# A quantised feed-forward block behind attention: turns by DMA, a ring of three units, and work moved between VectorE, ScalarE and GpSimd

## What was changed

Row tiles of groups 1 to 3 and the down weights are turned by DMA, straight from one SBUF tile to another; TensorE turns the first four row tiles only. Gate, up and SiLU have three buffers; the PSUM for TensorE's turns is the third buffer of gate and up. The hidden whole numbers have three buffers too. The maxima are taken over up to four units in one instruction. ScalarE converts 12 of 16 hidden tiles to bfloat16, VectorE the others (0, 5, 10, 15) and also rounds tile 0. VectorE adds the residual. The rounding of the down weights stands at other units, and ScalarE starts with one SiLU on a single column.

```diff
--- before.py
+++ after.py
...
 X_AT = {m: NI * (m // TPG - 1) + 2 * (m % TPG) for m in range(TPG, NRT)}
-D_AT = dict(enumerate((18, 20, 27, 29)))
+D_AT = dict(enumerate((8, 19, 30, 34)))
 SCALE_AT = 41
-TURNS = [(-1, "x", m) for m in range(TPG)] + sorted(
-    [(X_AT[m] + 2, "x", m) for m in X_AT] + [(D_AT[C - 1] + 3 + i, "d", i) for i in range(NI)])
+HR = 3
+GUR = 3
+TOP_SPANS = [(g, i0, i1) for g in range(RG) for i0, i1 in (((0, 4), (4, 8), (8, NI)) if g < RG - 1 else ((0, 4), (4, 8), (8, 10), (10, NI)))]
+LATE_TURNS = [(kind, k) for _, kind, k in sorted([(X_AT[m], "x", m) for m in X_AT] + [(D_AT[r] + 2, "d", r) for r in D_AT])]
+WHOLE_BY_DVE = (0, 5, 10, 15)
...
         wd_t = sb("wd_t", [P, NI, D], BF16)
-        h_int = sb("h_int", [P, 2, NI, QT], BF16)
-        silu = sb("silu", [P, 2, GR], F32)
+        h_int = sb("h_int", [P, HR, NI, QT], BF16)
+        silu = sb("silu", [P, GUR, GR], F32)
         ones = sb("ones", [P, P], F32)
...
         hx_scale = sb("hx_scale", [P, 2 * NI], F32)
-        h_top = sb("h_top", [P, UNITS], F32)
+        h_top = sb("h_top", [P, len(TOP_SPANS)], F32)
         tops = sb("tops", [P, 1], F32)
...
-        wt = ctx.enter_context(nc.psum_tensor("wt", [P, 2, 2 * 512], BF16))
-        gu = ctx.enter_context(nc.psum_tensor("gu", [P, 4, 512], F32))
+        gu = ctx.enter_context(nc.psum_tensor("gu", [P, 2, GUR, 512], F32))
+        wt = gu[:, :, GUR - 1, :].bitcast(BF16)
         dn = ctx.enter_context(nc.psum_tensor("dn", [P, 2, 512], F32))
-        names = ("consts chain wa_loaded wb_loaded d_loaded x2_loaded "
+        names = ("consts chain hx_ready wa_loaded wb_loaded d_loaded x2_loaded "
                  "top_spread tops_shared a_inv_ready x_rounded x_clipped x_whole d_inv_ready d_rounded d_whole turned copied "
-                 "gate_full up_full silu_done h_done h_rounded h_clipped h_whole diag_ready d_scale_full down_full down_free "
-                 "out_ready stored0 stored1")
+                 "x_turned0 x_turned1 d_turned gate_full up_full silu_done h_done h_rounded h_clipped h_whole_a h_whole_v "
+                 "diag_ready d_scale_full down_full down_free out_ready stored0 stored1")
         S = {n: sem("f_" + n) for n in names.split()}
...
             return hidden[:, TPG * g:TPG * (g + 1), i, :]
+        def turned_rows(m):
+            if m < TPG:
+                return S["turned"], m + 1
+            return S[f"x_turned{m % 2}"], 16 * ((m - TPG) // 2 + 1)
+        def whole_tile(m):
+            own = [k for k in range(m + 1) if (k in WHOLE_BY_DVE) == (m in WHOLE_BY_DVE)]
+            return S["h_whole_v" if m in WHOLE_BY_DVE else "h_whole_a"], len(own)
...
                 sp.dma_start(d_raw, w_down.rearrange("(r p) n -> p r n", p=P)).then_inc(S["d_loaded"], 16)
-                for g in range(2, RG):
-                    sp.wait_ge(S["x_whole"], TPG * (g - 1))
-                    if g == RG - 1:
-                        sp.wait_ge(done["xn_stored"], 16 * B)
-                    load_group(nc, sp, t["rows"], done, xn_dram, g)
-                sp.wait_ge(S["d_whole"], C)
+                sp.wait_ge(S["x_whole"], TPG)
+                load_group(nc, sp, t["rows"], done, xn_dram, 2)
+                for kind, k in LATE_TURNS:
+                    if kind == "x":
+                        sp.wait_ge(S["x_whole"], k + 1)
+                        sp.dma_start_transpose(xq_t[:, :, k * QT:(k + 1) * QT], x_int[q, k % 2, :]).then_inc(S[f"x_turned{k % 2}"], 16)
+                        if k == 2 * TPG - 1:
+                            sp.wait_ge(done["xn_stored"], 16 * B)
+                            load_group(nc, sp, t["rows"], done, xn_dram, RG - 1)
+                    else:
+                        sp.wait_ge(S["d_whole"], k + 1)
+                        if k:
+                            sp.wait_ge(S["d_turned"], 16 * k)
+                        sp.dma_start_transpose(wd_t[:, :, k * P:(k + 1) * P], d_int[:, k, :]).then_inc(S["d_turned"], 16)
                 sp.wait_ge(done["x2_stored"], 16 * B)
...
                 nc.gpsimd.memset(neg_magic[:], -MAGIC).then_inc(S["consts"], 1)
-                pool.wait_ge(S["x2_loaded"], 16)
-                for n in range(NRT):
-                    pool.wait_ge(S["down_free"], n + 2)
-                    nc.gpsimd.tensor_tensor(o_rows[q, n % 2, :], o_rows[q, n % 2, :], x2[q, n, :], ALU.add).then_inc(S["out_ready"], 1)
...
             def _(pe):
-                def turn(n):
-                    _, kind, m = TURNS[n]
-                    if n >= 2:
-                        pe.wait_ge(S["copied"], n - 1)
-                    if kind == "x":
-                        pe.wait_ge(S["x_whole"], m + 1)
-                        for k in range(C):
-                            ins = nc.tensor.transpose(wt[:, n % 2, k * QT:(k + 1) * QT], x_int[q, m % 2, k * P:(k + 1) * P],
-                                                      identb[q, q])
-                    else:
-                        pe.wait_ge(S["d_whole"], C)
-                        for r in range(C):
-                            ins = nc.tensor.transpose(wt[:, n % 2, r * P:(r + 1) * P], d_int[:, r, m * P:(m + 1) * P], identb[:])
+                def turn_first(m):
+                    if m >= 2:
+                        pe.wait_ge(S["copied"], m - 1)
+                    pe.wait_ge(S["x_whole"], m + 1)
+                    for k in range(C):
+                        ins = nc.tensor.transpose(wt[:, m % 2, k * QT:(k + 1) * QT], x_int[q, m % 2, k * P:(k + 1) * P], identb[q, q])
                     ins.then_inc(S["turned"], 1)
...
                 share_top(0)
-                for n in range(TPG):
-                    turn(n)
+                for m in range(TPG):
+                    turn_first(m)
+                pe.wait_ge(S["copied"], TPG)
                 for n in range(UNITS):
                     g, i = divmod(n, NI)
-                    if i == 0:
-                        m = TPG * (g + 1) - 1
-                        pe.wait_ge(S["copied"], [u[1:] for u in TURNS].index(("x", m)) + 1)
+                    if g and i == 0:
+                        for m in range(TPG * (g + 1) - 2, TPG * (g + 1)):
+                            pe.wait_ge(*turned_rows(m))
                     if n == 0:
...
                         pe.wait_ge(S["wb_loaded"], 32)
-                    if n >= 2:
-                        pe.wait_ge(S["h_done"], n - 1)
+                    if n >= GUR:
+                        pe.wait_ge(S["h_done"], n - GUR + 1)
                     for a, s in ((0, "gate_full"), (1, "up_full")):
                         for c in range(C):
-                            ins = nc.tensor.matmul(gu[:, 2 * a + n % 2, 0:GR], wgu_t[:, a, i, c * P:(c + 1) * P],
+                            ins = nc.tensor.matmul(gu[:, a, n % GUR, 0:GR], wgu_t[:, a, i, c * P:(c + 1) * P],
                                                    xq_t[:, c, g * GR:(g + 1) * GR], start=(c == 0), stop=(c == C - 1))
                         ins.then_inc(S[s], 1)
-                    for k, u in enumerate(TURNS):
-                        if u[0] == n:
-                            turn(k)
                     if n == SCALE_AT:
...
                 pe.wait_ge(S["down_free"], 1)
-                pe.wait_ge(S["copied"], len(TURNS))
+                pe.wait_ge(S["d_turned"], 16 * C)
                 for n in range(NRT):
-                    pe.wait_ge(S["h_whole"], n + 1)
+                    pe.wait_ge(*whole_tile(n))
                     if n >= 2:
...
                     for i in range(NI):
-                        ins = nc.tensor.matmul(dn[q, n % 2, :], h_int[:, n % 2, i, :], wd_t[:, i, :],
+                        ins = nc.tensor.matmul(dn[q, n % 2, :], h_int[:, n % HR, i, :], wd_t[:, i, :],
                                                start=(i == 0), stop=(i == NI - 1))
...
-                def copy_turned(n):
-                    _, kind, m = TURNS[n]
-                    act.wait_ge(S["turned"], n + 1)
-                    if kind == "x":
-                        ins = nc.scalar.activation(xq_t[:, :, m * QT:(m + 1) * QT],
-                                                   wt[:, n % 2, 0:C * QT].rearrange("p (c m) -> p c m", c=C), ACT.Copy)
-                    else:
-                        ins = nc.scalar.activation(wd_t[:, m, :], wt[:, n % 2, 0:D], ACT.Copy)
-                    ins.then_inc(S["copied"], 1)
+                def copy_turned(m):
+                    act.wait_ge(S["turned"], m + 1)
+                    nc.scalar.activation(xq_t[:, :, m * QT:(m + 1) * QT],
+                                         wt[:, m % 2, 0:C * QT].rearrange("p (c m) -> p c m", c=C), ACT.Copy).then_inc(S["copied"], 1)
+                nc.scalar.activation(silu[:, 0, 0:1], magic[:], ACT.Silu)
                 act.wait_ge(S["a_inv_ready"], 1)
...
                 copy_turned(TPG - 1)
+                act.wait_ge(S["consts"], 1)
+                act.wait_ge(S["hx_ready"], 1)
                 for n in range(UNITS):
...
```

(76 more changed lines are left out.)

## The program it belongs to

```python
def _act_fake_quant(x, clip_factor):
    scale = jax.nn.sigmoid(clip_factor) * jnp.max(jnp.abs(x)) / QMAX
    return jnp.clip(_ste_round(x / scale), -QMAX - 1.0, QMAX) * scale

def _weight_fake_quant(w):
    scale = jnp.max(jnp.abs(w), axis=1, keepdims=True) / QMAX
    return jnp.clip(_ste_round(w / scale), -QMAX - 1.0, QMAX) * scale
xq = _act_fake_quant(x, clip_x[0])
gate = jnp.einsum('bsh,ih->bsi', xq, _weight_fake_quant(w_gate))
up = jnp.einsum('bsh,ih->bsi', xq, _weight_fake_quant(w_up))
h = _act_fake_quant(jax.nn.silu(gate) * up, clip_down[0])
return jnp.einsum('bsi,hi->bsh', h, _weight_fake_quant(w_down))
...
x = x + _L0_xcond_ref(...)
x = x + _L0_ffn_ref(_layernorm(x, axis=-1), ...)
```

## The kernel as it stood

| what | value |
|---|---|
| median of three runs | 1516.38 us (1515.13 to 1516.86) |
| the profiled execution | 1519.05 us, its span 1517.3 us |
| mean granted TensorE clock | 0.966 |
| gate and up stage: first matmul to end of last maximum | 1368.03 to 1455.4 us |
| down stage: first matmul to start of the last scaling | 1460.61 to 1509.70 us |
| first product of a unit (VectorE, L1213) starts | 1371.31 us |
| rounding of one hidden tile (ScalarE, L1174), mean | 1.40 us |
| rounding of one block of down weights (ScalarE, L1161), mean | 1.56 us |
| conversion of one block of down weights (ScalarE, L1167), mean | 1.46 us |
| load of the down weights (2816 KB), issue to landing | 16.6 us |
| copies of turned tiles (ScalarE, L1137 and L1140) | 8.6 and 6.5 us busy |
| scaling of one output tile (VectorE, L1255), mean | 0.74 us |
| addition of the residual (GpSimd, L1059), mean | 1.69 us |
| turned tiles on TensorE (L1070 and L1075) | 6.5 and 4.2 us busy |

### Its profile

One profiled execution on the slowest core, in us unless ns is written; L12 is line 12 of the kernel. 1 busy time (PEld: TensorE's weight loads), 2 busy tenths in 40 slices (PEclk: granted clock), 3 DMA queues, 4 the chain that ended last, 5 costly groups with the idle time before them and its releaser, 6 DMA issues. The chain is left out here.

```text
span 1517.3 us, 28850 instructions
## 1 busy us (share of the span) xinstructions
PE 1364.2 (90%) x11489; PEld 924.3 (61%) x11489; DVE 1173.8 (77%) x1923; ACT 1021.1 (67%) x1592; POOL 73.7 (5%) x238
## 2 busy tenths in 40 slices
PE   2596999999999999999999999999999999549777
PEld 2464677667766776677667766776667666435343
DVE  7746788778878887788878887888787777537878
ACT  2637876788678767786787678767776666526770
POOL 0000000100010001000100010000000000000015
PEclk9698999999999999999999999999999999778999
DMA  7015567756675676567665676567664776544222
GB/s 275 8 53 98 94 116 142 140 107 117 140 139 107 117 149 130 113 110 157 129 118 109 148 139 117 109 140 133 125 114 81 136 156 116 102 113 158 50 72 73
DMA packets 493856, 180.13 MB, mean 119 GB/s; under 512 B 468988, under 2 KB 471852, under 8 KB 492700
## 3 DMA queue, kind: packets, MB, share of 16 engines
q1 hardware_dynamic: 493724, 178.29, 57.5%
HBM read 46.92 MB, written 13.89 MB: 40 GB/s over the span
## 5 line engine op out<-in xcount | busy, mean ns | idle before, releaser
L782 ACT ACTIVATE p_parts<-probs,linv 112x974 f16<-112x974 f32 x256 | 278.5, 1106 | 132.1 <-DMA p_t<-p_parts 115.7
L915 DVE SCALAR_TENSOR_TENSOR p_parts<-probs,linv,p_parts 112x974 f16<-112x974 f32 x256 | 305.7, 1229 | 31.5 <-ACT p_parts L782 31.1
L774 ACT ACTIVATE probs<-sc,nbias,scales 112x974 f32<-112x974 f32 x256 | 295.4, 1161 | 42.2 <-DVE p_parts L915 37.7
L904 DVE TENSOR_REDUCE mx<-sc 112x2 f32<-112x1948 f32 x128 | 279.6, 2185 | 54.5 <-PE sc L711 51.1
L641 PE MATMUL pj<-wkv_hi,xt_hi 128*128 128x256 f16 x1024 | 280.8, 274 | 0.0
L642 PE MATMUL pj<-wkv_lo,xt_hi 128*128 128x256 f16 x1024 | 280.3, 274 | 0.0
L643 PE MATMUL pj<-wkv_hi,xt_lo 128*128 128x256 f16 x1024 | 280.2, 274 | 0.0
L641 PE MATMUL pj<-xt_hi,wkv_hi 128*128 128x487 f16 x512 | 190.8, 373 | 0.8 <-DVE xt_lo L880 0.4
L642 PE MATMUL pj<-xt_lo,wkv_hi 128*128 128x487 f16 x512 | 190.3, 372 | 0.0
L643 PE MATMUL pj<-xt_hi,wkv_lo 128*128 128x487 f16 x512 | 189.4, 370 | 0.0
L726 PE MATMUL ob<-p_t,v_hi 128*64 128x224 f16 x2048 | 161.4, 262 | 6.3 <-DVE o_lo L920 6.3
(11 more groups left out here) (175 smaller groups left out, 2179.2 us busy)
## 6 DMA issues: line engine op xcount, KB each, us to landing
rows<-in_ctx SPq DMA_DIRECT2D x8, 1280.0 KB
kv_raw<-in_L_xcond_Wkv SPq DMA_DIRECT2D x4, 1024.0 KB, 8.9
p_t<-p_parts SPq DMA_TRANSPOSE x256, 4.6
rows<-in_x SPq DMA_DIRECT2D x8, 448.0 KB
x_res<-in_x SPq DMA_DIRECT2D x8, 448.0 KB, 3.9
x_scratch<-x_res SPq DMA_DIRECT2D x8, 448.0 KB, 4.2
xn_scratch<-x_res SPq DMA_DIRECT2D x8, 448.0 KB, 4.1
rows<-xn_scratch SPq DMA_DIRECT2D x8, 448.0 KB, 7.4
```

The costliest lines, as they stand in the source:

```text
L774: nc.scalar.activation(probs[0:QT, a, :].rearrange("q (n k) -> q n k", n=2), sc[0:QT, a, :, 0:KH], ACT.Exp, bias=nbias[0:QT, a:a + 1], sca ...
L782: nc.scalar.activation(p_parts[0:QT, a, 0, 0:KEYS], probs[0:QT, a, :], ACT.Copy, scale=linv[0:QT, a:a + 1]).then_inc(p_hi_done, 1)
L904: nc.vector.tensor_reduce(mx[0:QT], sc[0:QT, :, :, 0:KH], AX.XY, ALU.max).then_inc(mx_ready, 1)
L915: nc.vector.scalar_tensor_tensor(p_parts[0:QT, a, 1, 0:KEYS], probs[0:QT, a, :], linv[0:QT, a:a + 1], p_parts[0:QT, a, 0, 0:KEYS], ALU.mul ...
```

## Expected

VectorE was to bound the gate and up stage and TensorE the down stage: 8 us plus 5.5 us, 13.5 us off 1516.4 us, giving 1503 us, range 1497 to 1510 us; chance of faster 0.93.

## On the chip

The edit saved 0.75% of the run time.

The changed kernel takes 1504.52 us (median of four runs, 1502.87 to 1506.05); the kernel before, run beside it, takes 1516.59 us. The ratio is 0.9925, with a 95% interval of 0.9911 to 0.994: 12 us faster. The profiled execution has a span of 1504.1 us at a granted clock of 0.965.

A forecast was written before the change was run, and what follows sets the result against it.

The forecast's parts named there:

- 8 us for the gate and up stage: Gate and up stage: VectorE becomes the limit and the stage ends near 1446 us, 8 us less.
- 5.5 us for the down stage: Down stage: shorter matmul run, first conversion 0.7 us sooner, last addition 0.6 us less, together some 5.5 us.
- TensorE would be the limit: Down stage: VectorE and ScalarE need about 2.3 us a tile afterwards, so TensorE, at 2.60 us, sets the pace.
- 44.7 us against 49.1 us before: Down stage: forecast length after the change, against the length the prediction took for the kernel before.
- 15 tiles at 2.65 us: Down stage: after a first tile of 4.92 us cold, fifteen tiles were forecast at 2.65 us each.
- The first conversion: Start of the down stage: the first conversion of a hidden tile was to start 0.7 us sooner.
- 1.02 us before GpSimd began: Down stage before: VectorE's conversion was said to take about 1.02 us before GpSimd began, 1.76 us beside it.
- a ring of three units absorbs stalls: Gate and up stage: three buffers were to absorb stalls of 1.5 us that two units passed on.
- about 3 us of gaps: Gate and up stage: VectorE's forecast idle time, counting 1 to 2 us for the first row's DMA turn.
- 71.5 us of work: Gate and up stage: VectorE's forecast work from 1371.3 us on, giving with the gaps an end near 1446 us.
- The turns by DMA: Gate and up stage: the first row's turn queues behind the down weights' load, counted as 1 to 2 us of gaps.
- The feared other outcome: Late DMA turns stall VectorE or TensorE 2 us at nine tiles or more, about 1520 us; chance of slower 0.04.

## Afterwards

### Why the prediction was right in its sum and wrong in two steps

The sum was 1503 us (1497 to 1510), and 1504.52 us was measured. It was made of 8 us for the gate and up stage and 5.5 us for the down stage. The traces show 0 and about 12 us. Two errors cancelled, so that the sum came out within 1.5 us was luck.

**Main cause of the measured outcome: the down stage.** Before, VectorE clipped, converted and scaled each tile while GpSimd added, which took 3.15 us a tile, and TensorE (11 matmuls) waited for it. The conversion alone took 1.75 us of that beside GpSimd's addition, where it takes 0.80 us with GpSimd idle. Afterwards ScalarE converts 12 of 16 tiles and GpSimd is idle, VectorE adds, and the 176 matmuls run without a gap at 2.38 us a tile (from one of the last two scalings to the other, 1497.52 to 1499.90 us): the stage went from 51.9 to 40.8 us. With only the new down stage put into the kernel before, it took 1503.5 us: all of the gain. With the addition back on GpSimd the changed kernel took 1508.6 us, 4.1 us more, and with all conversions back on VectorE 1510.1 us, 5.6 us more. So each of the two moves is needed for the whole gain, and neither is all of it, as both kernels stay well below the 1516.6 us of the kernel before. The third buffer of whole numbers and the rounding of tile 0 by VectorE were not tried apart.

**The down stage: the mechanism was right, its size too small.** The prediction said that TensorE would be the limit, and it is. It put the stage at 44.7 us against 49.1 us before, and both numbers were off. 49.1 us ended at the scaling of the 15th tile, not the 16th: the stage was 51.9 us. And 15 tiles at 2.65 us were taken from 2.60 us a tile, which the chain before shows for 11 matmuls started afresh after a wait. In an unbroken row they take 2.38 us: 4 us over 15 tiles. The first conversion was forecast 0.7 us sooner and came 0.6 us sooner (3.3 us from the scale to the first matmul before, 2.7 us after), and the end shrank by 0.6 us, as forecast. One reading was wrong without harm to the sum: the conversion was said to take 1.02 us before GpSimd began, and it took 0.80 us.

**The step that failed: "a ring of three units absorbs stalls", about 3 us of gaps.** The prediction took VectorE as the limit of the gate and up stage, with 71.5 us of work and 3 us of gaps, and so an end near 1446 us. Its sum had slips: its terms add up to 72.5 us before anything is saved on the maxima; 1446 us is 9.4 us before 1455.4 us and not 8; and ScalarE was rid of 12.9 us of copies, not 15.1, as the first four row tiles stayed. None of them is the failure. VectorE's busy time in the stage was 66.7 us, less than forecast; the stage was 87.3 us long, as before. ScalarE waited 13.7 us at four roundings of down weights for a scale that VectorE made just then, and held back the SiLU of the next units; VectorE then stood 11.0 us. Before, ScalarE's wait was only 5.4 us, and VectorE's 4.8 us. With the rounding two units later (and the turns of its blocks after it) the kernel took 1494.7 us, 10 us less. The stage took 76.5 us and ended at 1443.5 us, near the 1446 us that were forecast. So the wait at the rounding is what cost the stage its gain. Why it grew from 5.4 us stays open. The timeline reads as if ScalarE spent the lead that a third buffer gives it at the rounding, but two buffers in the new stage were not tried, nor the old units for the rounding.

**What the rebuilt stage is worth.** With the new down stage behind both, the old gate and up stage without ScalarE's wait for the scale took 1502.1 us as a whole kernel, and the rebuilt one without that wait 1494.7 us. So turns by DMA with fewer copies on ScalarE, three buffers and the longer maxima together give about 7 us, and in the kernel as changed the longer waits took all of it. Which of them gives how much was not tried apart. In the kernel as changed the maxima over several units give nothing: with one for each unit the kernel took 1503.9 us against 1504.5 us. The wait at the rounding was 13.8 us then, so it does not come from the long maxima.

**The turns by DMA** cost what was forecast (1 to 2 us): 1.5 us of waiting, once, behind the load of the down weights. The feared other outcome, that they return so late that the kernel takes 1520 us, did not come: the median turn of a row tile landed after 2.4 us.

### What to carry to other kernels

A rebuilt stage can give nothing because the engine that fills its ring of buffers waits elsewhere: here four waits for a fresh scale hid about 7 us of gain. Before a buffer is added, look at what the producer of the ring also does, and put that work behind what it needs (two units more gave 10 us here). Take the time of a group of matmuls from a place where they run unbroken, and count the instances of a stage, lest its last one is missed.

### What the runs showed of the hardware

VectorE's conversion of 128x1232 numbers from float32 to bfloat16 takes 0.80 us alone and 1.75 us where GpSimd is already adding two SBUF tiles; it ends 0.66 us after GpSimd's addition. The same holds the other way round. GpSimd's addition takes 1.26 us alone and 1.75 us where it starts some 0.15 us after VectorE's clip has begun (0.79 us, float32 in SBUF). VectorE's scaling, which reads PSUM, showed no such stretch: all 16 took 0.74 to 0.75 us in the kernel with the addition back on GpSimd, also one that started at 1484.38 us, beside an addition that had started at 1483.41 us. The Trainium skill says that VectorE in a mode that uses two SBUF ports and GpSimd share a pair of ports as an exclusive lock, so that the later one waits for the whole instruction of the other ("SBUF — State Buffer", section "SBUF: two separate sides"). The trace agrees: whichever started later is the one that took longer, and the conversion ends not quite its own length behind GpSimd's addition.

A turn by DMA from SBUF to SBUF in bfloat16 landed 2.4 us after its issue for 112x512 and 3.5 us for 128x1408.

Eleven matmuls with 512 columns took 2.60 us where TensorE had waited for the data, and 2.38 us in an unbroken row. The granted clock was 1.00, the upper of the two levels (2.4 GHz), in both stretches (1480 to 1500 us before, 1470 to 1499 us after).
